# Attention scores from 32 float32r rows in two row groups, with three rotating pairs of PSUM banks

**Profiler page.** How to read it: one execution, slowest core, us unless ns; L and a number is a source line. 1 busy time by engine, 2 the same in 40 slices (tenths; PEclk the granted TensorE clock), 3 DMA queues, 4 the chain that set the end, 5 groups by cost and what they waited for, 6 DMA issues and landing times.

```text
span 3848.9 us, 54876 instructions
## 1 busy us (share of the span) xinstructions
PE 3139.2 (82%) x17528; PEld 1323.2 (34%) x17528; DVE 2664.3 (69%) x5187; ACT 1682.5 (44%) x2192; POOL 381.5 (10%) x327
## 2 busy tenths in 40 slices
PE   4599999899974444465999998999748999999996
PEld 1133444366641000121444343666521222222224
DVE  7677777255547999886777772555578887878843
ACT  1045555633215555310555555332101666666673
POOL 5100000000001333350000000000040000000001
PEclk8589999999986555575999998999865999999997
DMA  3300110000000000022010000000060011111000
GB/s 86 88 17 17 25 25 17 1 1 0 0 10 0 0 0 0 16 57 78 17 25 25 17 17 1 1 0 1 6 148 19 20 25 30 30 28 30 18 5 26
DMA packets 63563, 89.03 MB, mean 23 GB/s; under 512 B 11240, under 2 KB 38376, under 8 KB 62568
## 3 DMA queue, kind: packets, MB, share of 16 engines
q1 hardware_dynamic: 63320, 85.86, 9.0%
HBM read 59.87 MB, written 22.54 MB: 21 GB/s over the span
## 4 chain that ended last, share of the span: by engine, by line
PE 61%; DVE 22%; issue 9%; POOL 3%; ACT 2%; SPq 1%; DMA 1%; DVEq 0%; POOLq 0%; ACTq 0%
PE psum L394 15%; PE psum L461 13%; PE psum L732 11%; PE psum L488 9%; DVE q_stack L1191 6%; PE psum L721 6%; DVE m_max L526 5%; DVE m_max L528 4%; DVE q_stack L1186 2%; ACT e_t L619 2%; PE psum L397 1%; PE psum L492 1%; PE psum L202 1%; PE psum L427 1%; PE psum L903 1%
## 5 line engine op out<-in xcount | busy, mean ns | idle before, releaser
L619 ACT ACTIVATE e_t<-psum 128x1024 f32<-128x1024 f32 (+3 forms) x1280 | 1105.0, 897 | 711.6 <-PE psum L488 383.2
L394 PE MATMUL psum<-k_stack,q_stack 96*128 96x512 bf16 (+3 forms) x2560 | 883.3, 379 | 181.5 <-DMA k_stack<-k_dram 69.5
L526 DVE TENSOR_REDUCE m_max<-psum 128x1 f32<-128x512 f32 (+3 forms) x1536 | 792.7, 554 | 317.4 <-PE psum L394 173.5
L528 DVE TENSOR_REDUCE m_max<-psum 128x4 f32<-128x512 f32 x1024 | 650.0, 686 | 154.8 <-PE psum L394 147.6
L488 PE MATMUL psum<-q_stack,k_stack 120*128 120x512 bf16 (+4 forms) x2560 | 719.2, 352 | 32.3 <-issue 22.9
L461 PE MATMUL psum<-e_t,v_unit 128*9 128x512 f32 (+3 forms) x5120 | 594.0, 535 | 1.1 <-ACT e_t L619 0.7
L394 PEld LDWEIGHTS psum<-k_stack,q_stack 96*128 96x128 bf16 x2560 | 224.7, 98 | 1019.6 <-DVE m_max L528 450.2
L732 PE MATMUL psum<-h_t,k_stack 128*128 128x512 f32 x1024 | 466.9, 600 | 8.5 <-DVE e_t L820 8.5
L820 DVE TENSOR_TENSOR e_t<-e_t,psum 128x512 f32<-128x512 f32 x256 | 175.4, 688 | 289.6 <-ACT e_t L861 288.1
L861 ACT ACTIVATE e_t<-psum 128x512 f32<-128x512 f32 x256 | 152.0, 597 | 498.5 <-PE psum L732 498.4
L488 PEld LDWEIGHTS psum<-q_stack,k_stack 97*128 97x128 bf16 (+1 forms) x2560 | 242.7, 99 | 235.3 <-ACT e_t L619 72.4
(11 more groups left out here) (164 smaller groups left out, 2497.8 us busy)
## 6 DMA issues: line engine op xcount, KB each, us to landing
q_stack<-q_dram SPq DMA_DIRECT2D x144, 192.0 KB
q_dram<-q_parts SPq DMA_DIRECT2D x120, 128.0 KB, 2.3
k_stack<-k_dram SPq DMA_DIRECT2D x48, 192.0 KB
k_stack<-k_dram SPq DMA_DIRECT2D x96, 48.0 KB
k_stack<-in_w SPq DMA_DIRECT2D x2, 2048.0 KB, 14.5
k_dram<-k_parts SPq DMA_DIRECT2D x24, 128.0 KB
q_stack<-m_t SPq DMA_DIRECT2D x64, 48.0 KB
q_stack<-in_zero_rows SPq DMA_DIRECT2D x3, 768.0 KB
```

Source lines behind the costliest of these rows:

```text
L394: ins = pe.matmul(psum[:, n % 2, 0:w], q_stack[0:SROWS, head, qt * P:(qt + 1) * P], k_stack[0:SROWS, g if causal else head, c * CH:c * CH ...
L526: ins = dve.tensor_reduce(m_max[:, qt, s, c:c + 1], psum[:, n % 2, 0:w], AX.X, ALU.max)
L528: ins = dve.tensor_reduce(m_max[:, qt, s, 4 * c:4 * c + 4], psum[:, n % 2, :].rearrange("p (j k) -> p j k", k=P), AX.X, ALU.max)
L619: act.activation(e_t[:, k % 2, 2 * p:2 * p + 2, off:CH], psum[:, 3 + 2 * p:5 + 2 * p, off:CH], ACT.Exp).then_inc(e_ready, 1)
```

**Starting point.**

| | us |
|---|---|
| median of 3 runs | 3851.33 |
| lowest and highest run | 3848.01, 3853.37 |
| span of the profiled execution | 3848.9 |
| TensorE busy | 3139.2 (82%) |
| VectorE busy | 2664.3 (69%) |
| ScalarE busy | 1682.5 (44%) |
| GpSimd busy | 381.5 (10%) |

**Computes.**

```python
scores = jnp.einsum('bqhd,bkhd->bhqk', q, k) * scale
causal = jnp.tril(jnp.ones((S, S), dtype=bool))
scores = jnp.where(causal[None, None], scores, jnp.finfo(scores.dtype).min)
probs = jax.nn.softmax(scores, axis=-1)
attn = jnp.einsum('bhqk,bkhd->bqhd', probs, v).reshape(B, S, NH * HD)
```

```python
s_blk = jnp.einsum('bhqd,bhkd->bhqk', q, k_blk) * scale
m = jnp.max(s_blk, axis=-1, keepdims=True)
e = jnp.exp(s_blk - m)
num = num + jnp.einsum('bhqk,bhkd->bhqd', e, v_blk)
den = den + jnp.sum(e, axis=-1, keepdims=True)
```

**Patch.** The change rewrites the attention. Queries and keys are split into two parts instead of three, a float32r value and the rest, and the four products of parts take 32 rows (with the rows for the maxima 33 or 48). Two heads lie in two row groups of the array, from partition 0 and from partition 64, and write two neighbouring banks. PSUM has three such pairs of banks; a plan worked out when the program is built hands them in turn to scores (for VectorE) and to transposed scores (for ScalarE). VectorE takes the maxima of both banks in one instruction of up to 1024 columns. In the causal attention the diagonal blocks of four query tiles share one piece, with one 512-column mask product per bank; narrow pieces of two query tiles are joined as well. The mask of the transposed scores is gone: GpSimd sets the upper triangle of the exponentials to zero before the value products. The maxima of a unit are now complete one unit ahead (8 or 12 pieces further), not two. The values are read where they lie, without a copy by GpSimd. All loops over the units are written out. The diff, cut to its core:

```diff
+ROWS = 4 * HD
+HALF = 64
+TILES = HEADS // 2
...
+def score_pieces(causal):
+    out = []
+    for pair in range(HPG // 2):
+        if causal:
+            out += [(pair, [(qt, qt * P, P, True) for qt in range(4 * i, 4 * i + 4)]) for i in range(2)]
+            out += [(pair, [(qt, 0, CH, False)]) for qt in range(4, TPB)]
+            out += [(pair, [(3, 0, 3 * P, False)]), (pair, [(7, CH, 3 * P, False)])]
+            out += [(pair, [(2, 0, 2 * P, False), (6, CH, 2 * P, False)]),
+                    (pair, [(1, 0, P, False), (5, CH, P, False)])]
+        else:
+            out += [(pair, [(qt, c * CH, CH, False)]) for qt in range(TPB) for c in range(CPB)]
+    return out
+def max_column(blocks):
+    row = [0 if diagonal else (2 if k0 >= CH else 1) for _, k0, _, diagonal in blocks]
+    at = [TPB * r + x[0] for r, x in zip(row, blocks)]
+    return at[0], (at[1] - at[0] if len(at) > 1 else 1)
+def score_plan(causal, pieces, ksteps, early, units):
+    n_s, n_k = len(pieces), len(ksteps)
+    cost_s = [2 * sum(x[2] for x in blocks) * 1.05 + 130 for _, blocks in pieces]
+    cost_e = [2 * (CH - (max(0, kt * P - h * CH) if causal else 0)) * 0.84 + 100 for h, kt in ksteps for _ in range(2)]
+    done_by, slots, last, n_slot = {}, {}, {}, 0
+    def place(kind, n):
+        nonlocal n_slot
+        slot = n_slot % 3
+        n_slot += 1
+        before = last.get(slot)
+        slots[kind, n] = (slot, before[1] + 1 if before and before[0] == "score" else 0,
+                          before[1] + 1 if before and before[0] == "exp" else 0)
+        last[slot] = (kind, n)
+    for n in range(n_s + early):
+        place("score", n)
+    for u in range(units):
+        first = (u + 1) * n_s + early
+        spent_s = spent_e = 0.0
+        n = first
+        for k in range(n_k):
+            for p in range(2):
+                place("exp", 2 * (u * n_k + k) + p)
+                spent_e += cost_e[2 * k + p]
+                start = n
+                while n < first + n_s and spent_s + cost_s[n % n_s] / 2 <= spent_e / sum(cost_e) * sum(cost_s):
+                    spent_s += cost_s[n % n_s]
+                    n += 1
+                if (k, p) == (n_k - 1, 1):
+                    n = first + n_s
+                done_by[u, k, p] = (min(start, units * n_s), min(n, units * n_s))
+                for m in range(*done_by[u, k, p]):
+                    place("score", m)
+    return done_by, slots
...
+        q_rep = nc.alloc_sbuf_tensor_at("q_rep", [P, TILES, S], F32R, offset=q_at)
+        k_rep = nc.alloc_sbuf_tensor_at("k_rep", [P, TILES, S], F32R, offset=k_at)
...
-                    hi, mid, lo = (q_parts[:, c, i, :] for i in range(3))
-                    link(dve.tensor_copy(hi, work[:, 0, :]))
-                    link(dve.tensor_tensor(work[:, 1, :], work[:, 0, :], hi, ALU.subtract))
-                    link(dve.tensor_copy(mid, work[:, 1, :]))
-                    dve.tensor_tensor(lo, work[:, 1, :], mid, ALU.subtract).then_inc(q_ready, 1)
+                    dve.wait_ge(q_out[c], 2 * 16 * b)
+                    high, low = (q_parts[:, c, i, :] for i in range(2))
+                    link(dve.tensor_copy(high, work[:, 0, :]))
+                    dve.tensor_tensor(low, work[:, 0, :], high.bitcast(F32), ALU.subtract).then_inc(q_ready, 1)
...
-                        for slot, part in enumerate((0, 1, 2, 0, 1)):
-                            sp.dma_start(q_dram[:, slot, :, ds(b * S + c * CH, CH)], q_parts[:, c, part, :])\
+                        for part in range(2):
+                            sp.dma_start(q_dram[:, part, :, ds(b * S + c * CH, CH)], q_parts[:, c, part, :].bitcast(F32))\
                               .then_inc(q_out[c], 16)
                         sp.wait_ge(kp_ready, ch + 1)
-                        for part in range(3):
-                            sp.dma_start(k_dram[0:kv_heads, part, :, ds(b * S + c * CH, CH)],
-                                         k_parts[0:krows, c, part, :]).then_inc(k_out[c], 16)
-            def score_pe(pe, b, g, n, first=False):
-                qt, s, c = chunks[n]
-                v = GROUPS * b + g
-                if n == 0:
+                        for slot in range(4):
+                            sp.dma_start(k_dram[0:kv_heads, slot, :, ds(b * S + c * CH, CH)],
+                                         k_parts[0:krows, c, slot // 2, :].bitcast(F32)).then_inc(k_out[c], 16)
...
+            def score_pe(pe, n):
+                u, (pair, blocks) = n // NS, pieces[n % NS]
+                b, g = divmod(u, GROUPS)
+                if n % NS == 0:
                     pe.wait_ge(stack_in[g], 6 * 16 * (b + 1))
-                if not (first and n < 2):
-                    pe.wait_ge(score_free, v * NC + n - 1)
-                head = HPG * g + s
-                w = min(CH, (qt + 1) * P - c * CH) if causal else CH
-                diag = causal and qt // 4 == c
-                ins = pe.matmul(psum[:, n % 2, 0:w], q_stack[0:SROWS, head, qt * P:(qt + 1) * P],
-                                k_stack[0:SROWS, g if causal else head, c * CH:c * CH + w], start=True, stop=not diag)
-                if diag:
-                    ins = pe.matmul(psum[:, n % 2, w - P:w], ident_b[:, :], mask_s[:, :], start=False, stop=True)
+                slot, reduced, taken = slots["score", n]
+                if reduced:
+                    pe.wait_ge(score_free, reduced)
+                if taken:
+                    pe.wait_ge(e_ready, taken)
+                diagonal = blocks[0][3]
+                if diagonal:
+                    for j in range(2):
+                        pe.matmul(psum[:, 2 * slot + j, :], ident_b[:, :], mask_s[:, :], start=True, stop=False)
+                for i, (qt, k0, w, _) in enumerate(blocks):
+                    o0 = sum(x[2] for x in blocks[:i])
+                    for j in range(2):
+                        lanes = slice(HALF * j, HALF * j + ROWS)
+                        ins = pe.matmul(psum[:, 2 * slot + j, o0:o0 + w],
+                                        q_rep[lanes, 2 * g + pair, qt * P:(qt + 1) * P],
+                                        k_rep[lanes, k_tile(g, pair), k0:k0 + w], start=not diagonal,
+                                        stop=not diagonal or i == len(blocks) - 1)
                 ins.then_inc(score_full, 1)
...
+            def reduce_dve(dve, n):
+                u, (pair, blocks) = n // NS, pieces[n % NS]
+                slot = slots["score", n][0]
+                dve.wait_ge(score_full, n + 1)
+                if n % NS == 0 and u >= 2:
+                    dve.wait_ge(m_ready, u - 1)
+                w, m = blocks[0][2], len(blocks)
+                heads = slice(2 * pair, 2 * pair + 2)
+                if causal:
+                    first, step = max_column(blocks)
+                    dst = m_max[:, u % 2, 0:HPG * 3 * TPB].rearrange("p (s x) -> p s x", s=HPG)[:, heads, first:first + step * (m - 1) + 1:step]
+                else:
+                    qt, k0 = blocks[0][0], blocks[0][1]
+                    m, w = 4, P
+                    dst = m_max[:, u % 2, qt * HPG * TPB:(qt + 1) * HPG * TPB].rearrange("p (s x) -> p s x", s=HPG)[:, heads, k0 // P:k0 // P + 4]
+                src = psum[:, 2 * slot:2 * slot + 2, 0:m * w].rearrange("p s (m w) -> p s m w", w=w)
+                dve.tensor_reduce(dst, src, AX.X, ALU.max).then_inc(score_free, 1)
...
+            def maxima_dve(dve, v, link):
+                link.at(v if not causal else 0)
+                dve.wait_ge(score_free, (v + 1) * NS)
+                dve.wait_ge(mt_full, turns * v)
+                if causal:
+                    dve.tensor_reduce(m_part[:, 0:HPG * TPB].rearrange("p (j i q) -> p i j q", j=2, i=2).bitcast(F32),
+                                      m_max[:, v % 2, 0:HPG * 3 * TPB].rearrange("p (i j x q) -> p i j q x", i=2, j=2, x=3),
+                                      AX.X, ALU.max, negate=True).then_inc(m_ready, 1)
+                else:
+                    flat = m_max[:, v % 2, :].rearrange("p (a j) -> p a j", j=TPB)
+                    part = m_part[:, :].rearrange("p (a i j) -> p a i j", i=2, j=TPB)
+                    link(dve.tensor_scalar(part[:, :, 0, :], flat, -1.0, None, ALU.mult))
+                    dve.scalar_tensor_tensor(part[:, :, 1, :], flat, -1.0, part[:, :, 0, :].bitcast(F32), ALU.mult,
+                                             ALU.subtract).then_inc(m_ready, 1)
...
+            def st_pe(pe, u, k, p):
+                b, g = divmod(u, GROUPS)
+                h, kt, off, _ = span(k)
+                slot, reduced, taken = slots["exp", 2 * (NK * u + k) + p]
+                if k == p == 0:
+                    pe.wait_ge(m_in[g], n_mdma * 16 * (b + 1))
+                pe.wait_ge(score_free, reduced)
+                pe.wait_ge(e_ready, taken)
+                q0 = h * CH + off
+                for j in range(2):
+                    lanes = slice(HALF * j, HALF * j + rows)
```

(138 more changed lines are left out.)

353 lines of the change are left out of this document (100 added, 253 removed).

**Effect.** New time over old: 1.0686, so slower.

The changed kernel took 4116.79 us (median of 4 runs, 4084.14 to 4138.55) against 3850.12 us before (4 runs): 1.0686 times as long, 95% interval 1.0636 to 1.0735. The profiled execution had a span of 4119.8 us. The mean granted TensorE clock was 0.748 of full speed; before it was 0.862.

A forecast was written before the change was run, and what follows sets the result against it. It took a loop between VectorE and TensorE as the bound. Savings of 100 and 20 us (ring), 75 and 20 us in each of two causal attentions, and 10 us (splitting) sum to 320 us: 3530 us, range 3400 to 3660.

The forecast's parts named there:

- The sign: Whole kernel: faster by over 0.2% at 0.90, within 0.2% at 0.01, slower at 0.09.
- lesser losses: Whole kernel: a lower granted clock if TensorE idles more, and maxima only one unit ahead; no size given.
- The strongest rival named: Ring score matmuls: float32r at float32 pace, step about 5 us, kernel near 4500 us; slower in all 0.09.
- The size of the gain at full clock: Whole kernel: all savings together, 320 us.
- VectorE's price of 1.23 us: Ring maxima: one joined instruction of 1024 columns costs 1.23 us, so VectorE needs 2.46 us a step.
- the prologues: Start of each attention: shorter, some 20 us saved in each, in the ring together with shorter maxima arithmetic.
- The ring's step: Unmasked attention: a key step falls from about 3.27 to 2.85 us, 100 us over sixteen steps times 15 units.
- A causal unit: Each causal attention: a unit falls from 35 to 30 us, saving 75 us over 15 units.
- 15 of the 16 units: All attentions: step and unit savings were multiplied by 15 shared units.
- an allowance: Ring step: 2.85 us expected, not VectorE's 2.46, as bank pairs rotate in one order through two consumers behind value products.
- The cheaper splitting of queries and keys: Before the attention: fewer splitting operations save some 10 us in all.

**Why the prediction was wrong.**

**The main cause.** The change cut the score matmuls of the causal attention from 96 or 97 occupied rows of the array to 32 or 33 for each of two heads that run at once in two row groups. With them TensorE was granted 1.2 GHz instead of 2.4 GHz for most of both stages: about 558 and 496 us of their exponentials against 22 us each before. With the rows filled up to 63 and 64 by ones against zeros, and no other work, the kernel took 3700.84 us instead of 4116.79, at a clock of 1.00 from 300 to 600 us. In the other direction, the kernel before with 32 and 33 rows instead of 96 and 97 took 4952.51 us instead of about 3850, at a clock of 0.50 (it leaves out the larger products, so the numbers that pass through the array differ there too). With the rows left at 32 and 33 and 768 extra matmuls over 128 rows beside them, whose result nobody reads, it took 3955.30 us at a clock of 0.95. At full clock the change is no loss anywhere: every one of the three attentions is then shorter than before.

That the number of rows sets off the clock is shown in both directions. By which path is open: more rows also hid the weight loads under the matmuls ahead, and fewer rows exposed them, and no run changed one without the other. Two numbers speak against the loads. With the extra matmuls they stayed in the open at a clock of 0.95. And in the kernel before with fewer rows the score and mask columns streamed for about 156 of 300 us, against 160 with all rows (an estimate from their counts and widths), at half the clock.

**The sign.** The prediction was 3530 us, with 0.90 for faster. It named a lower granted clock among "lesser losses", tied it to TensorE idling more, and gave it no price. That step failed. TensorE did not idle: in the causal attentions it was open 97 to 98% of the time, at a mean clock near 0.6. They took 759.4 and 733.6 us from the first score to the last exponential, against 606.8 and 605.4 before and 549.0 and 551.5 with the rows filled up: 281 us lost against the kernel before, some 390 us against the same work at full clock. The Trainium skill, "TensorE: Matmul & The Clock Gate", section "What's actually happening", sets the clock by how busy TensorE has recently been. By that rule, read from the busy share, the full clock would have come back within these stages. The trace has 0.50 without a break from 318 to 442 us, with TensorE busy 122.66 of the 124 us, so the busy share of a profile can't be used for it, and the measurement decides (window, length, TensorE's busy time, granted clock, DMA share, GB/s):

```profile
318.00:442.00 124.00, 122.66 (x554) 0.50 0.06 19
```

**How half clock costs time.** One ring step of the changed kernel at half clock, where TensorE has all the time (start, duration, engine, instructions, idle before):

```profile
3298.27 0.79 PE L585 MATMUL psum<-q_rep,k_rep 48*128 48x512 f32 x2
...
3298.99 0.80 PE L476 MATMUL psum<-k_rep,q_rep 32*128 32x512 f32 x2
...
3301.16 1.90 PE L605 MATMUL psum<-e_t,v_all 128*9 128x512 f32 x8
...
3302.99 0.79 PE L585 MATMUL psum<-q_rep,k_rep 48*128 48x512 f32 x2
```

Four fills of 0.72 us and a value group that holds the engine for 1.83 us (3301.16 to 3302.99, where the next step begins) make a step of 4.72 us. At full clock the same step took 3.11 us. The causal attentions ran at half clock for most of their length, the ring for about 135 us of its exponentials. The ring still came out even, 897.5 us against 898.2, because its start got shorter.

**The strongest rival named** was float32r at the pace of float32, with a fill of about 1 us. It did not come about. At full clock a pair of two heads fills both banks in 0.43 us, of which the weight load takes 0.19 us, and both 512-column matmuls end within 0.50 us. The Trainium skill's same page, section "Why this matters for your kernels", says that matmuls of few rows in separate row groups run at once; the trace agrees. It gained no time here: in the kernel before two heads also took 0.44 us, one after the other with their loads hidden (3301.38 to 3301.82 us).

**The size of the gain at full clock was too large as well.** With the rows of all three attentions filled up (63 and 64 in the causal ones, 48 and 64 in the ring) the kernel took 3697.42 us, a gain of 152 us, not 320. From the first score to the last exponential the ring took 856.0 us against 898.2, a gain of 42 where 120 were expected; the causal ones 549.0 and 551.5 against 606.8 and 605.4, gains of 58 and 54 where 95 each were expected. VectorE's price of 1.23 us was right (1224 ns), and the prologues, counted with about 20 us each, gave that or more: from the first score to the first exponential the causal attentions took 44.8 us each instead of 67.3 and 67.4, the ring 53.9 instead of 98.5.

The terms that were mis-sized are the steps and units. The ring's step was to fall from 3.27 to 2.85 us and save 100 us. Its exponentials took 802.0 us from the first start to the last, against 799.7 before: they saved nothing, and the ring's 42 us are its prologue. By count a step went from 3.27 us (367 exponentials, two per step, in 600 us) to 3.22 us (373, in the changed kernel from 3400 to 4000 us, at full clock), and a step with nothing else in it took 3.12 us already before, as long as in the changed kernel (start, duration, engine, instructions, in the kernel before):

```profile
3302.78 1.05 PE L461 MATMUL psum<-e_t,v_unit 128*9 128x512 f32 x8
...
3305.90 1.05 PE L461 MATMUL psum<-e_t,v_unit 128*9 128x512 f32 x8
```

A causal unit was to fall from 35 to 30 us. With the causal rows filled up it took about 31.9 us (226 exponentials from 300 to 600 us, 24 in a unit), and the two stretches of exponentials took 504 and 507 us instead of 540 and 538. The prediction counted 15 of the 16 units (one sequence and four heads each) with scores for a later unit beside them, before and after; before, there were 14. With the maxima only one unit ahead, the scores of one unit move out of the prologue into these stretches, which is part of why the prologue gained and the stretches did not. One step at full clock in the changed kernel:

```profile
3402.93 1.05 PE L605 MATMUL psum<-e_t,v_all 128*9 128x512 f32 x8
...
3403.91 0.50 PE L585 MATMUL psum<-q_rep,k_rep 48*128 48x512 f32 x2
...
3404.54 1.94 ACT L697 ACTIVATE e_t<-psum 128x1024 f32<-128x1024 f32 x2
...
3404.88 2.50 DVE L498 TENSOR_REDUCE m_max<-psum 128x8 f32<-128x1024 f32 x2 [0.61 <-PE psum L476]
...
3405.61 0.50 PE L476 MATMUL psum<-k_rep,q_rep 32*128 32x512 f32 x2 [0.35 <-ACT e_t L697]
...
3406.04 1.05 PE L605 MATMUL psum<-e_t,v_all 128*9 128x512 f32 x8
```

The ring's step is a closed loop. The value group holds TensorE until 3403.91; the first fill reaches ScalarE at 3404.54; its exponential ends about 3405.5 (1.02 us each, an estimate from ScalarE's row), and only then is that pair of banks free for the second score fill, which TensorE waits for (0.35 us); the next value group stands behind that fill, at 3406.04. That is 0.98 + 0.63 + about 1.07 + 0.43 = 3.11 us. The prediction counted VectorE's 2.46 us and an allowance; it should have followed one pair of banks from ScalarE through TensorE's order of instructions to the next. VectorE is busy about 2.5 us of it, and the third pair of banks did not free it from the value group: one loop took the place of another of the same length. Filling up the rows of both sizes in the ring made the fills start closer together and left the step as it was, which is what such a loop would do:

```profile
3102.13 0.50 PE L591 MATMUL psum<-q_rep,k_rep 64*128 64x512 f32 x2
...
3102.47 0.40 PE L482 MATMUL psum<-k_rep,q_rep 48*128 48x512 f32 x2
...
3102.70 0.39 PE L591 MATMUL psum<-q_rep,k_rep 64*128 64x512 f32 x2
...
3105.22 0.50 PE L591 MATMUL psum<-q_rep,k_rep 64*128 64x512 f32 x2
```

That the loop closes there is read from the waits; it was not taken apart by a run.

**What held.** The joined maxima, the joined masks and the clearing on GpSimd were no loss: with these kept and the causal bf16 stacks of 96 rows put back the kernel took 3680.32 us, 170 us less than before. What each of them gave was not measured. The cheaper splitting of queries and keys, counted with 10 us, gave about 1 us where it can be read: the first scores of the first attention start at 138.0 us instead of 138.9.

**What to carry to other kernels.**

Packing a short contraction (the dimension summed over) into a few rows of the array saved no time per pair of heads here, 0.43 us against 0.44, and cost the clock of everything that shares the engine. When a change lowers the number of occupied rows, read the granted clock beside the busy share: a TensorE that is open nearly all the time at 0.50 is a warning, and unchanged matmuls that grew longer confirm it. Filling the row group with zeros against finite values is a cheap test and here also a cure. And when a ring of buffers serves two consumers, price a step by following one buffer around, not by the busiest engine: here VectorE needed about 2.5 of 3.11 us.

**What the runs showed of the hardware.**

- With 32 and 33 occupied rows instead of 96 and 97, and the same bf16 instructions and columns, the granted clock of a stage went from 0.98 to 0.50 (the values in the rows differed too). With 63 and 64 rows in each of two row groups it was 1.00, with 32 and 33 about 0.6. Where between these it turns was not measured.
- The same steps ran at both levels. In the ring of the changed kernel the clock was 0.50 in every 10 us from 3130 us, before the first scores, until about 3332 us, the last 130 us of it in the same key steps that then ran at full clock for over 700 us. Four 128-row transposes of a finished unit ran just ahead of the rise, at 3331.31 us, but the same four at 3251.7 and 3292.5 us were followed by no rise. What tipped it is open. The changed kernel's own times spread over 54 us, those of the kernel before over 5 us.
- The float32r weight loads did not overlap the matmuls ahead of them where a 32-row matmul followed a 48-row one: fills started 0.43 us apart at full clock. Where both had more than 32 rows (48 and 64) they started 0.34 and 0.23 us apart in the step shown, with the next load open during the stream before it.
- bf16 loads behaved alike. With 96 and 97 rows a 512-column matmul followed another after 0.23 us with its 0.10 us load hidden; with 32 and 33 rows beside the 128-row mask products the load stood ahead of each matmul (0.43 us from a 384-column one to the next at half clock, 0.32 us of it the stream).
